# Two offloaded pairs instead of three in every third attention block, and the product with the inverted denominators on VectorE

## What was changed

In every third block (2, 5, 8, ..., 62: 21 of the 64) VectorE takes two pairs instead of three, those of full even groups (0, 1) and (4, 5) in place of (0, 1), (3, 4) and (7, 8); ScalarE makes the exponential of the 1024 columns left. In all blocks the multiplication by the inverted denominators is an instruction of VectorE in the next block: ahead of the last pair's product in a block with three pairs, after everything else in one with two. GpSimd has no work left in this stage but the load of the final weights.

```diff
--- before.py
+++ after.py
@@ -1585,6 +1585,7 @@
 R_NG = len(R_GROUPS)
 R_PERIODS = (R_NG + 1) // 2
 R_DVE = ((0, 1), (3, 4), (7, 8))
+R_DVE_SHORT = ((0, 1), (4, 5))
 R_LAG = (4, 4, 4)
 R_LOG2E = 1.4426950408889634
 R_POLY = (37.680594202715774, 23.055844212042253, 12.3100630297816, -0.1567153994302212)
@@ -1596,19 +1597,28 @@
     return 2 * (i // 3) + (i % 3) // 2
 
 
+def r_dve(n):
+
+    return R_DVE_SHORT if NT * (n + 1) % 3 == 0 else R_DVE
+
+
+R_FIRST = [sum(len(r_dve(x)) for x in range(n)) for n in range(len(R_WINS) + 1)]
+
+
 def r_split():
 
     out = {}
     for n in range(len(R_WINS)):
         full = [k for k in range(0, R_NG, 2) if NT * n <= R_GROUPS[k][0]
                 and R_GROUPS[k][0] + 2 <= NT * (n + 1)]
-        for j, (x, y) in enumerate(R_DVE):
-            out[full[x]] = (len(R_DVE) * n + j, 1)
-            out[full[y]] = (len(R_DVE) * n + j, 0)
+        for j, (x, y) in enumerate(r_dve(n)):
+            out[full[x]] = (R_FIRST[n] + j, 1)
+            out[full[y]] = (R_FIRST[n] + j, 0)
     return out
 
 
 R_SPLIT = r_split()
+R_BLOCK = [n for n in range(len(R_WINS)) for _ in r_dve(n)]
 
 
 def r_plan():
@@ -1631,7 +1641,7 @@
             values.append(held[-1])
 
         for p in sorted(p for p in late if late[p][0] <= m):
-            add(p // len(R_DVE), *late.pop(p)[1])
+            add(R_BLOCK[p], *late.pop(p)[1])
         end = R_KTS if last else 3 * m + 2
         closed = False
         while i < end and (not closed or last):
@@ -1646,7 +1656,7 @@
                 else:
                     x, d1 = kept.pop(p)
                     add(n, x, right)
-                    late[p] = (min(m + R_LAG[p % len(R_DVE)], NT * (n + 1) // 3),
+                    late[p] = (min(m + R_LAG[p - R_FIRST[n]], NT * (n + 1) // 3),
                                ((-1 - p, 0, kt), d1))
             else:
                 add(n, left, right)
@@ -1804,7 +1814,6 @@
     B = K.ra
     c = K.dve
     split = sorted(R_SPLIT)
-    nj = len(R_DVE)
     v.tensor_scalar(B.top[:], K.a1.cb[:], R_LOG2E * 2.0 ** 23, R_TOP * 2.0 ** 23, OP.mult,
                     OP.add).then_inc(*c.up())
     v.memset(B.ones32[:], 1.0).then_inc(B.s_c, 1)
@@ -1861,13 +1870,31 @@
         v.wait_ge(*c.now())
         v.reciprocal(B.rc[:], B.tot[:]).then_inc(B.s_rc, 1)
 
+    def scaled(n):
+        jp, vv, w = R_WINS[n]
+        v.wait_ge(B.s_pav, n + 1)
+        v.wait_ge(B.s_bc[n % 2], 32 * (n // 2 + 1))
+        v.tensor_tensor(K.aoT1[2 * jp + vv][:, 512 * w:512 * w + 512], B.pavc[n % 2][:],
+                        B.bc[n % 2][:], OP.mult).then_inc(B.s_ao, 1)
+
     for n in range(len(R_WINS)):
-        p = nj * n
+        p = R_FIRST[n]
         first(2 * p)
         if n:
             evac(n - 1)
         first(2 * p + 1)
         bits(p)
+        if len(r_dve(n)) == 2:
+            recips(n - 1)
+            third(p)
+            product(p)
+            first(2 * p + 2)
+            first(2 * p + 3)
+            bits(p + 1)
+            third(p + 1)
+            product(p + 1)
+            scaled(n - 1)
+            continue
         first(2 * p + 2)
         if n:
             recips(n - 1)
@@ -1881,20 +1908,12 @@
         first(2 * p + 5)
         bits(p + 2)
         third(p + 2)
+        if n:
+            scaled(n - 1)
         product(p + 2)
     evac(len(R_WINS) - 1)
     recips(len(R_WINS) - 1)
-
-
-def pool_ra(g, K):
-    B = K.ra
-    for n, (jp, vv, w) in enumerate(R_WINS):
-        g.wait_ge(B.s_pav, n + 1)
-        g.wait_ge(B.s_bc[n % 2], 32 * (n // 2 + 1))
-        g.tensor_tensor(K.aoT1[2 * jp + vv][:, 512 * w:512 * w + 512], B.pavc[n % 2][:],
-                        B.bc[n % 2][:], OP.mult).then_inc(B.s_ao, 1)
-
-
+    scaled(len(R_WINS) - 1)
 
 
 def sp_fin(sp, K):
@@ -2609,7 +2628,6 @@
     pool_r(g, K)
     stage_end(g, K, 7)
     pool_fin_weights(g, K)
-    pool_ra(g, K)
     stage_end(g, K, 8)
     pool_fin(g, K)
```

## The program it belongs to

```python
q = (x @ w_q).reshape(B, S, 16, 64).transpose(0, 2, 1, 3)   # S = 4096
k = (x @ w_k).reshape(B, S, 4, 64).transpose(0, 2, 1, 3)
v = (x @ w_v).reshape(B, S, 4, 64).transpose(0, 2, 1, 3)
q = _apply_rope(q); k = _apply_rope(k)
k = jnp.repeat(k, 4, axis=1); v = jnp.repeat(v, 4, axis=1)
scores = jnp.einsum('bhqd,bhkd->bhqk', q, k) * scale
attn = jax.nn.softmax(scores, axis=-1)
out = jnp.einsum('bhqk,bhkd->bhqd', attn, v)
out = out.transpose(0, 2, 1, 3).reshape(B, S, D_MODEL)
return out @ w_o
```

## Baseline

| what | value |
|---|---|
| time, median of 3 runs | 4835.66 us (4829.16 to 4884.43) |
| profiled execution's own time | 4823.9 us, span 4822.3 us |
| busy, whole span | PE 4086.2 us (85%), ACT 3739.6 (78%), DVE 2887.0 (60%), POOL 412.0 (9%) |
| layer 1's attention, first to last exponential | 2799.7 to about 4678 us |
| 2799.7 to 4700.0 us: busy | PE 1498.00, DVE 1614.84, ACT 1799.94, POOL 103.88 us |
| same stretch, granted clock | 0.96 |

### Profiler output for the unedited kernel

One profiled execution on the slowest core, in us unless ns is written; L12 is line 12 of the kernel. 1 busy time (PEld: TensorE's weight loads), 2 busy tenths in 40 slices (PEclk: granted clock), 3 DMA queues, 4 the chain that ended last, 5 costly groups with the idle time before them and its releaser, 6 DMA issues.

```text
span 4822.3 us, 89699 instructions; the slowest of 8 cores (4791.4 to 4822.3 us)
## 1 busy us (share of the span) xinstructions
PE 4086.2 (85%) x30560; PEld 1362.9 (28%) x30560; DVE 2887.0 (60%) x3812; ACT 3739.6 (78%) x3419; POOL 412.0 (9%) x433
## 2 busy tenths in 40 slices
PE   6859979999998999987998978777878787777768
PEld 3422212222222333343444422222222222222224
DVE  6742221222322333377764778888888888888873
ACT  5738978998898999852222489999999999999970
POOL 2210110000000000021002310000000000000001
PEclk9958988999999999998999999999999999999999
DMA  4150341120103000173333100000000000000008
GB/s 106 58 122 22 76 71 28 33 68 25 33 26 91 17 17 26 36 235 136 105 105 120 49 29 15 15 17 15 15 15 15 16 15 15 15 15 17 15 24 268
DMA packets 207656, 258.10 MB, mean 54 GB/s; under 512 B 103412, under 2 KB 146421, under 8 KB 205556
## 3 DMA queue, kind: packets, MB, share of 16 engines
q1 hardware_dynamic: 184724, 183.67, 13.3%
q0 software_dynamic: 22496, 68.70, 5.5%
HBM read 195.16 MB, written 92.26 MB: 60 GB/s over the span
## 4 chain that ended last, share of the span: by engine, by line
PE 52%; ACT 25%; issue 10%; DVE 7%; DMA 6%; ACTq 0%; POOL 0%; DVEq 0%; SPq 0%; POOLq 0%
ACT l_PT L1799 17%; ACT l0a_PT L783 7%; PE l_PS L1735 7%; PE l_PAV L1757 5%; PE l0f_PS L1096 5%; PE l0f_PAV L1110 4%; PE l0a_PS L653 4%; PE l_PLH L1431 3%; PE f_PP L715 3%; PE l0a_PS L661 2%; PE l0a_PAV L680 2%; PE g_PK L1975 2%; PE g_PV L2002 2%; PE g_PR L1988 2%; PE l0a_PSM L688 2%
## 5 line engine op out<-in xcount | busy, mean ns | idle before, releaser
L1799 ACT ACTIVATE l_PT<-l_PS,bound 128x1536 bf16<-128x1536 f32 (+1 forms) x1365 | 1799.9, 1455 | 84.5 <-PE l_PS L1735 83.1
L783 ACT ACTIVATE l0a_PT<-l0a_PS 128x1536 bf16<-128x1536 f32 (+6 forms) x922 | 1031.2, 1164 | 139.4 <-PE l0a_PS L661 127.5
L1735 PE MATMUL l_PS<-l_qw,l_kT 64*128 64x512 bf16 x4096 | 696.2, 388 | 388.7 <-ACT l_PT L1799 310.6
L1757 PE MATMUL l_PAV<-l_PT,l_V 128*64 128x512 bf16 x3712 | 543.1, 396 | 0.0
L1158 ACT ACTIVATE l0f_PT<-l0f_PS,bound 128x1536 bf16<-128x1536 f32 (+1 forms) x330 | 475.8, 1500 | 57.6 <-PE l0f_PS L1096 55.5
L1735 PEld LDWEIGHTS l_PS<-l_qw,l_kT 64*128 64x128 bf16 x4096 | 163.3, 93 | 934.6 <-issue 934.6
L653 PE MATMUL l0a_PS<-l0a_shift,l0a_ones 32*128 32x512 bf16 (+3 forms) x2304 | 362.1, 385 | 75.1 <-ACT l0a_PT L783 68.9
L661 PE MATMUL l0a_PS<-l0a_qT,l0a_kT 32*128 32x512 bf16 (+3 forms) x2304 | 360.5, 380 | 0.0
L1820 DVE TENSOR_SCALAR l_u<-l_PS,l_top 128x512 uint32<-128x512 f32 x384 | 287.9, 750 | 116.8 <-PE l_PS L1735 114.0
L1768 PE MATMUL l_PSM<-l_PT,l_ones 128*32 128x512 bf16 x3712 | 352.1, 392 | 0.0
L1835 DVE SCALAR_TENSOR_TENSOR l_wb<-l_wa,l_mt 128x1024 f32<-128x1024 f32 x192 | 278.5, 1450 | 20.4 <-DVE l_wa L1832 0.5
(11 more groups left out here) (247 smaller groups left out, 5236.4 us busy)
## 6 DMA issues: line engine op xcount, KB each, us to landing
l_x<-x SPq DMA_DIRECT2D x32, 512.0 KB, 3.5
tail_x<-x SPq DMA_DIRECT2D x32, 512.0 KB, 5.1
x<-tail_x SPq DMA_DIRECT2D x32, 512.0 KB, 3.8
g_x<-x SPq DMA_DIRECT2D x32, 512.0 KB, 4.5
a<-g_x POOLq DMA_DIRECT2D x32, 512.0 KB, 4.1
l_bc<-recs SPq DMA_DIRECT2D x128, 128.0 KB, 3.0
fin_x<-a SPq DMA_DIRECT2D x32, 512.0 KB, 6.2
out<-fin_x POOLq DMA_DIRECT2D x32, 512.0 KB, 6.3
```

The source lines that it names most:

```text
L783: a.activation(cols(B.PT[k % A_NPT], cnt, lead), cols(B.PS[k % 2], cnt, lead), AF.Exp, bias=0.0, scale=1.0).then_inc(B.s_exp, 1)
L1735: ins = pe.matmul(B.PS[k % 2][:, o:o + 512], A.kT[v][64 * ii:64 * ii + 64, 128 * kt:128 * kt + 128], B.qw[n % 2][64 * ii:64 * ii + 64, :], ...
L1757: ins = pe.matmul(B.PAV[64 * ii:64 * ii + 64, :], A.V[:, 256 * kt + 64 * gr:256 * kt + 64 * gr + 64], probs(pair[ii]), start=(j == 0), sto ...
L1799: a.activation(B.PT[k % R_NPT][:, lo:hi], B.PS[k % 2][:, lo:hi], AF.Exp, bias=K.a1.cb[:], scale=0.125).then_inc(B.s_exp, 1)
```

## Measured

Change in run time: -0.86%.

Over 20 runs of each kernel the time went from 4845.11 us to 4808.25 us (medians); the ratio to before is 0.9914, 95% interval 0.989 to 0.9939. The forecast was 4801 us.

The account below looks back on a forecast made before the run. The prediction took ScalarE's exponentials to bound layer 1's attention: idle time falling from 84.5 to about 32 us gains 52 us, 18 us more exponential work leaves -34 us net, giving 4801 us, range 4780 to 4832 us.

Parts of the forecast that it names:

- The bound and the place of the stops: Layer 1's attention: ScalarE's exponentials bound the time; its 84.5 us idle sits at 21 third-block edges, 4.0 us each.
- The first stop: At the 21 edges, ScalarE's wait of about 1.5 us, from the next block's late first score copy, should go.
- The second: At the same edges, the wait behind evacuation and the late second score copy only shrinks; 1.5 us per edge left.
- The price of 1024 more elements on ScalarE in 21 blocks: Longer exponentials on ScalarE in the short blocks: 0.86 us each, 18 us for 21.
- The move of the multiplication by the inverted denominators from GpSimd to VectorE: Layer 1's attention: VectorE's work stays about level with its own 0.65 us multiply; the wait behind it should be absorbed.
- The sum: Layer 1's attention: 52 us less idle time against 18 us more ScalarE work, net -34 us.
- The time: Whole kernel: 4801 us predicted, range 4780 to 4832 us.
- The rival that the prediction named: Second wait grows by the first's loss; multiply delays 43 other edges 0.4 us each: 18 + 17 us more, 4870 us.
- The rival that GpSimd's freedom from VectorE made the gain: Layer 1's attention: no GpSimd instruction beside VectorE brings the gain, spread over blocks; edges still idle about 4 us each.

## Review

### Why the prediction was right, and where a step missed

The cause of the gain. The exponentials on ScalarE bound layer 1's attention, and after every third block they stopped twice: VectorE was still at the block's third pair (a pair is 1024 score columns whose exponentials VectorE makes in ScalarE's place), so the next block's first score copy came late, TensorE could not overwrite the score tile, and ScalarE had nothing to do. Two early pairs in those 21 blocks take the first stop away. The change brought the stage from 1876.6 to 1842.3 us; with the shorter blocks alone, and the multiplication by the inverted denominators still on GpSimd, it took 1839.2 us; with the same two pairs but the second of them late in the block it took 1896.0 us. The work is the same in the last case, so the place of the pair is the cause, worth 53.7 us there.

A part of the gain came through TensorE's clock, which the prediction did not have in its sum. Before the change the granted clock dropped at 120 of the 168 edges (21 on each of 8 cores) and the stops there were 4.05 us, against 2.43 us at edges with full clock; after it, at 61 edges, with 1.71 us against 0.88 us. At full clock alone the change would save 1.55 us an edge, 33 us; the other 18 us of the 51 us that the edges lost are an estimate of what fewer and cheaper clock drops brought. No run set the clock; this is read from the edges as the traces sort them.

Point by point:

- The bound and the place of the stops: right. Of ScalarE's 83 to 87 us of idle time 74 to 77 us lay at the 21 edges, 3.6 us each and not 4.0, as 8 to 11 us lie elsewhere; in the edge at 3240 us the stops were 1.78 and 2.18 us.
- The first stop (forecast at about 1.5 us) goes: right. It was 1.47 us in the mean. After the change TensorE no longer waits for the first score copy (2.13 us before, at 3240 us), and ScalarE enters the edge without a stop.
- The second only shrinks, to 1.5 us per edge, 32 us of idle time in all, because the evacuation (VectorE's copies of the finished block's values and sums out of PSUM) still stands ahead of the second score copy: right in the outcome, and the reason given for what is left was right. With the evacuation put after that copy the stage fell by another 28.1 us, to 1814.2 us. 33.6 to 36.4 us were left, but only 1.18 us an edge, 25 us in all, lay at the edges. And at full clock this stop hardly shrank, from 1.01 to 0.88 us; it was its growth at edges with a lower clock (2.56 us before, 1.71 us after, and at half as many edges) that went. That the size came out near is in part luck.
- The price of 1024 more elements on ScalarE in 21 blocks: right, a little high. 18 us were forecast from 1.97 - 1.11 = 0.86 us each; measured in busy time were 15 us as the median of the cores, and 17.2 us from slowest core to slowest core.
- The move of the multiplication by the inverted denominators from GpSimd to VectorE leaves VectorE's load level, and the wait behind it is absorbed at no cost: this step missed, by little. In the change it cost 1842.3 - 1839.2 = 3.1 us. None of it lies at the 21 edges (1.18 us of stops at each with the multiply on either engine), where the multiply comes after both pairs; it lies between them, 2.5 us of it in stops of 0.25 us which the profile puts down to no wait. That it was so little hung on the shorter blocks. With the multiply alone moved, and three pairs in every block, the stage took 1891.2 us, 14.6 us more than before: the multiply then stands ahead of the last step of the third pair's exponentials, which the edge waits for, and the first stop at full clock grew from 1.43 to 1.76 us. The multiply takes 0.69 us, near the 0.65 us estimated.
- The sum: -34 us forecast for the stage, -34.3 us measured. So close a match is luck: a price that was 3 us too high and idle time that fell by 3 us too little, about as much as the moved multiply cost, cancelled.
- The time: 4808.25 us against 4801 us forecast; 37 us below before by medians, 30 to 53 us below by the interval of the ratio (0.989 to 0.9939 of 4845 us).
- The rival that the prediction named did not come. The second stop did not grow by what the first lost, and the multiply did not cost 17 us at the other 43 edges but 3.1 us in all.

The rival that GpSimd's freedom from VectorE made the gain falls, as moving the multiply alone made the stage 14.6 us longer. The slowing itself is real: a VectorE instruction with two SBUF inputs took 2.10 us beside the GpSimd multiply, not 1.23 us. The GpSimd multiply started at 3020.35 us and took 1.28 us; the VectorE instruction started at 3020.60 us and ended 1.07 us after it. The Trainium skill, page "SBUF — State Buffer", section "Who interferes with whom", says that a VectorE instruction with two SBUF inputs contends with a GpSimd instruction that reads SBUF. It adds that the order of issue decides which of the two is held up. This trace agrees with both: GpSimd started first, and VectorE took 0.87 us longer. That time was VectorE's to spare: with the multiply alone moved, VectorE's mean wait before the next score copy grew from 0.03 to 0.89 us.

### What to carry to other kernels

Ask of work that is offloaded to a second engine not how much it is but when its last piece ends: here the bound engine took back 15 us of work and lost 49 us of idle time for it (medians of the cores). An instruction that is moved costs by what stands behind it in its new queue, so a 0.69 us multiply ahead of the value that the next block waits for cost 14.6 us in all, and 3.1 us where it stood ahead of nothing urgent. Look for copies that free a buffer for the bound engine and stand behind copies that free nothing it waits for: to put the evacuation of 21 blocks behind the next score copy brought 28.1 us, against 34.3 us for the change itself. And where a stop varies from one place to the next, read the granted clock beside it before you size it: the same stop was 1.01 us at full clock and 2.56 us below it.

### What the runs showed of the hardware

A stop can leave a second cost in TensorE's clock. After the change, TensorE sat idle for 1.81 us before the scores at 3093.17 us; the windows of that core are, with start and end in us, busy time and count of PE, PEld, DVE, ACT and POOL, and then the granted clock, DMA share and GB/s:

```profile
3088.00:3093.00 5.00, 3.30 (x30) 0.90 (x26) 2.78 (x4) 4.93 (x5) 0.00 (x0) 1.00 0.00 0
3093.00:3098.00 5.00, 4.83 (x30) 1.19 (x32) 3.99 (x5) 3.30 (x3) 0.00 (x0) 0.66 0.07 5
3098.00:3103.00 5.00, 4.09 (x34) 1.07 (x30) 4.66 (x8) 5.00 (x5) 0.00 (x0) 1.00 0.18 30
```

The granted clock fell from 1.00 (2.4 GHz) to 0.66 over the next 5 us, so part of them ran at 1.2 GHz, and the timeline has the next two-tile scores at 1.03 us instead of 0.61 us:

```profile
3096.53 1.03 PE L1745 MATMUL l_PS<-l_qw,l_kT 64*128 64x512 bf16 x4
```

The exponential behind them, at 3097.67 us, waited 0.83 us. In the kernel before the same shows at 3240 us, with 0.71 and 0.61 granted in the two stretches of 5 us from 3238 us on, after TensorE had waited 2.13 us; at the edge of 3007 us in the kernel after, TensorE waited almost as long (1.72 us), the clock stayed at 1.00 and only the one stop of 0.86 us stands. The length of that wait alone does not decide: on the same core TensorE waited 1.72 us at 4132 us as well, and there the clock fell and the stops were 1.27 and 0.43 us. What decides was not tried. What the runs do show is how often it fell. Before the change TensorE waited twice at an edge, for 1.7 to 2.1 us each time, and the clock fell at 120 of 168 edges; after it TensorE waited once, for 1.7 to 1.9 us, and the clock fell at 61; with the evacuation behind the second score copy it waited nowhere at an edge for as much as 1 us, and the clock was below full at 6. This fits the 28.1 us of that last step, more than the 18 us that the stop at full clock alone would give (0.88 us at 21 edges): the stops at the edges, with those at a lower clock, were 25 us in all, and ScalarE's busy time fell by 4 us too (medians of the cores, 1815.5 to 1811.6 us).
